# Loading W_qkv in the mixture's block and making its high parts on ScalarE instead of GpSimd

**Profile.** One profiled execution on the slowest core, in us unless ns is written; L12 is line 12 of the kernel. 1 busy time (PEld: TensorE's weight loads), 2 busy tenths in 40 slices (PEclk: granted clock), 3 DMA queues, 4 the chain that ended last, 5 costly groups with the idle time before them and its releaser, 6 DMA issues. The chain is left out here.

```text
span 2087.0 us, 26139 instructions
## 1 busy us (share of the span) xinstructions
PE 1878.1 (90%) x8776; PEld 1319.2 (63%) x8776; DVE 1153.5 (55%) x2604; ACT 789.1 (38%) x1516; POOL 490.8 (24%) x627
## 2 busy tenths in 40 slices
PE   6996999999865999689979999998989999999996
PEld 4564555555645777447855555554758888888885
DVE  5566666666575445294336666664754444444443
ACT  2243666666162455331005666665052112121110
POOL 0002334442512333110002334332501111111110
PEclk8987999999986999899988999999989999999998
DMA  7103334343452566791022434434330000000002
GB/s 285 61 1 78 90 88 118 86 105 94 182 230 87 193 209 213 259 354 36 1 49 54 108 85 98 102 83 126 140 138 1 30 31 31 31 0 30 31 1 81
DMA packets 73053, 209.75 MB, mean 101 GB/s; under 512 B 19168, under 2 KB 19808, under 8 KB 67680
## 3 DMA queue, kind: packets, MB, share of 16 engines
q1 hardware_dynamic: 66688, 187.71, 29.3%
q0 software_dynamic: 6240, 20.45, 2.9%
HBM read 113.48 MB, written 35.65 MB: 71 GB/s over the span
## 5 line engine op out<-in xcount | busy, mean ns | idle before, releaser
L1054 ACT ACTIVATE at_pt<-bank 128x512 f32<-128x512 f32 (+3 forms) x768 | 323.4, 496 | 207.4 <-PE bank L983 206.9
L1090 DVE CUSTOM_DVE_ANT_0 bank<-bank,neg_row 128x128 f32<-128x128 f32 (+3 forms) x512 | 241.8, 514 | 219.5 <-PE bank L948 219.4
L983 PE MATMUL bank<-at_qs,at_ks 128*128 128x512 f32 (+3 forms) x768 | 266.8, 387 | 28.7 <-ACT at_pt L1054 26.1
L973 PE MATMUL bank<-at_pt,at_ve 128*64 128x512 f32 (+3 forms) x1536 | 290.3, 499 | 0.0
L948 PE MATMUL bank<-at_ks,at_qs 96*128 96x512 f32 (+3 forms) x768 | 242.7, 374 | 37.3 <-DMA at_ks<-at_kh 34.4
L983 PEld LDWEIGHTS bank<-at_qs,at_ks 128*128 128x128 f32 x768 | 139.1, 191 | 172.0 <-issue 74.1
L883 POOL TENSOR_SCALAR_AFFINE_SELECT at_pt<-at_pt 128x256 f32<-128x256 f32 x256 | 110.3, 432 | 458.7 <-ACT at_pt L1054 456.9
L1924 PE MATMUL bank<-h_l1b_hi,ffn_whi 128*128 128x512 f32 x512 | 200.1, 391 | 8.1 <-DVE h_l1b_lo L2054 8.1
L1924 PE MATMUL bank<-h_l1b_hi,ffn_wlo 128*128 128x512 f32 x512 | 199.8, 390 | 0.0
L1924 PE MATMUL bank<-h_l1b_lo,ffn_whi 128*128 128x512 f32 x512 | 199.8, 390 | 0.0
L2066 POOL TENSOR_TENSOR ffn_hidlo<-ffn_hid,ffn_hidhi 128x512 fp32r<-128x512 f32 x64 | 82.6, 1290 | 474.7 <-ACT ffn_hidhi L1973 474.7
(11 more groups left out here) (317 smaller groups left out, 3356.2 us busy)
## 6 DMA issues: line engine op xcount, KB each, us to landing
moe_wo<-in_L_ffn_wo SPq DMA_DIRECT2D x39, 512.0 KB, 4.0
at_qs<-at_qh SPq DMA_DIRECT2D x128, 128.0 KB, 2.3
at_ks<-at_kh SPq DMA_DIRECT2D x128, 128.0 KB, 2.4
wmod<-in_L_wmod SPq DMA_DIRECT2D x12, 1024.0 KB, 11.2
at_ks<-at_kl SPq DMA_DIRECT2D x64, 128.0 KB, 2.4
at_qs<-at_ql SPq DMA_DIRECT2D x64, 128.0 KB, 2.3
k_l<-inverse SPq DMA_DIRECT2D x64, 128.0 KB, 2.7
moe_wi<-in_L_ffn_wi SPq DMA_DIRECT2D x8, 1024.0 KB, 7.9
```

The costliest lines, as they stand in the source:

```text
L973: mm = nc.tensor.matmul(POD[64 * a:64 * a + 64, at:QC], ve[p][:, tb, a, :], pt[s % PTS][:, a, at:QC], start=(tb == 0), stop=(tb == 4 * c + 3))
L983: nc.tensor.matmul(PS2[u % 3][:, at:QC], ks[p][:, a, tb * P:(tb + 1) * P], qs[p][:, a, c * QC + at:(c + 1) * QC], start=True, stop=True).t ...
L1054: nc.scalar.activation(pt[s % PTS][:, a, at:QC], PS2[u % 3][:, at:QC], ACT.Exp).then_inc(s_exp, 1)
L1090: nc.vector.tensor_tensor_reduce(out=here, in0=here, in1=t.neg_row[:, QC - n:QC], scale=-1.0, scalar=3e38, op0=ALU.add, op1=ALU.min, accum ...
```

**Timings so far.**

| what | us |
|---|---|
| median of three runs | 2088.73 |
| lowest and highest | 2084.09, 2092.99 |
| the profiled execution, its time | 2088.71 |
| its span | 2087.0 |
| busy: PE, DVE, ACT, POOL | 1878.1, 1153.5, 789.1, 490.8 |

**Computes.**

```python
h = _layernorm(x) * (1 + cb) + sb                      # layer 0
x = x + gb * _L0_ffn_ref(h, w_gate, wi_0, wi_1, wo)    # mixture, 8 experts, 2 for each token
h = _layernorm(x) * (1 + ca) + sa                      # layer 1
kqv = h @ Wqkv + bqkv                                  # x: [2, 1024, 512], Wqkv: [512, 1536]
...
hidden = fwht(_silu(h @ W1.T) * (h @ W3.T))            # later in layer 1
out = hidden @ W2.T
```

**Patch.** W_qkv's three transfers and that of its bias are issued in the mixture's block, behind those of W2's rows and ahead of the four saves of x. Its high parts are made in the same block by ScalarE, ahead of its five copies of mixed rows, and GpSimd's part of the norm's block is gone. The buffers of the bias, of the mixing matrix and of `new` move so that nothing overlaps, and the semaphores are made once for the whole kernel.

```diff
@@ layer_norm
-        @block.gpsimd
-        def _(pool):
-            if weights is not None:
-                for part in range(3):
-                    weights.high(nc.gpsimd, part)
@@ class QkvLoads
-        self.bias = t.at("bqkv", [P, 3 * KC], F32, 176)
+        self.bias = t.at("bqkv", [P, 3 * KC], F32, 180.5)
...
-        self.s_w, self.s_whi, self.s_wlo, self.s_bias = [sem(f"qkv_w{i}") for i in range(3)], sem("qkv_whi"), sem("qkv_wlo"), sem("qkv_bias")
+        self.s_whi, self.s_wlo, self.s_bias, *self.s_w = t.s_qkv
...
-    def high(self, pool, part):
-        pool.wait_ge(self.s_w[part], 16)
-        pool.tensor_copy(self.w_hi[:, part, :, :], self.w[:, part, :, :]).then_inc(self.s_whi, 1)
+    def high(self, act, part):
+        act.wait_ge(self.s_w[part], 16)
+        act.activation(self.w_hi[:, part, :, :], self.w[:, part, :, :], ACT.Copy).then_inc(self.s_whi, 1)
@@ class RowMixer
-        self.across = t.at("mix_across", [P, P], F32, 177)
+        self.across = t.at("mix_across", [P, P], F32, 176)
@@ sparse_experts
-    new = [t.at(f"moe_new{i}", [P, D], F32, W + 2 * i) for i in range(2)]
+    new = [t.at(f"moe_new{i}", [P, D], F32, W + 48.5 + 2 * i) for i in range(2)]
...
             mixer.load(sp)
+            qkv.load(sp, t)
             for g in range(NT // 4):
                 sp.wait_ge(s_add, 4 * g + 4)
...
+            for part in range(3):
+                qkv.high(nc.scalar, part)
             for u in range(mixer.FIRST):
                 mixer.keep(nc.scalar, psum[4 + u % 4], u)
@@ build
-        layer_norm(nc, ctx, t, sem, psum, x, h, 1, 0, "ln1a", tmp=64, stats_done=True, mixer=mixer, weights=qkv,
-                   prefetch=lambda: qkv.load(nc.sync, t))
+        layer_norm(nc, ctx, t, sem, psum, x, h, 1, 0, "ln1a", tmp=64, stats_done=True, mixer=mixer, weights=qkv)
```

More of the change, by code:

```diff
@@ L618, with __init__ @@
 class QkvLoads:
-    def __init__(self, t, sem):
+    def __init__(self, t):
         self.w = t.at("wqkv", [P, 3, KC, D], F32, 128)
-        self.bias = t.at("bqkv", [P, 3 * KC], F32, 176)
+        self.bias = t.at("bqkv", [P, 3 * KC], F32, 180.5)
         self.w_lo = t.at("qkv_wlo", [P, 3, KC, D], FR, 128)
         self.w_hi = t.at("qkv_whi", [P, 3, KC, D], FR, 152)
-        self.s_w, self.s_whi, self.s_wlo, self.s_bias = [sem(f"qkv_w{i}") for i in range(3)], sem("qkv_whi"), sem("qkv_wlo"), sem("qkv_bias")
+        self.s_whi, self.s_wlo, self.s_bias, *self.s_w = t.s_qkv
     def load(self, sp, t):
@@ L1389, in store, with sparse_experts @@
                      self.rows[:, u, :]).then_inc(self.s_st, 16)
-def sparse_experts(nc, t, sem, psum, moe, h, x, d_res, mixer):
+def sparse_experts(nc, t, sem, psum, moe, h, x, d_res, mixer, qkv):
     W, R = moe.WORK, moe.ROUTE
@@ L2230, in build @@
         t.s_mix = [ctx.enter_context(nc.semaphore(f"mix_{n}")) for n in ("across", "done", "ev", "st", "saved", "in0", "in1", "in2", "in3")]
+        t.s_qkv = [ctx.enter_context(nc.semaphore(f"qkv_{n}")) for n in ("whi", "wlo", "bias", "w0", "w1", "w2")]
         t.s_proj = [[ctx.enter_context(nc.semaphore(f"proj{layer}_{n}"))
@@ L2316, in build @@
         mixer = RowMixer(t, d["L1_ffn_W2"], d_turned)
-        sparse_experts(nc, t, sem, psum, moe, h, x, d_res, mixer)
+        qkv = QkvLoads(t)
+        sparse_experts(nc, t, sem, psum, moe, h, x, d_res, mixer, qkv)
         renew()
         h = region("h_l1a", 32, [P, B, KC, S])
-        qkv = QkvLoads(t, sem)
-        layer_norm(nc, ctx, t, sem, psum, x, h, 1, 0, "ln1a", tmp=64, stats_done=True, mixer=mixer, weights=qkv,
-                   prefetch=lambda: qkv.load(nc.sync, t))
+        layer_norm(nc, ctx, t, sem, psum, x, h, 1, 0, "ln1a", tmp=64, stats_done=True, mixer=mixer, weights=qkv)
         q_all, k_all = region("q_l1", 0, [P, B * KC, S]), region("k_l1", 64, [P, B * KC, S])
```

**After the run.** Change in run time: +0.26%.

| | kernel before | changed kernel |
|---|---|---|
| median of 20 runs, us | 2088.61 | 2093.55 |
| lowest and highest, us | 2084.09, 2092.99 | 2090.05, 2099.93 |
| span of the profiled execution, us | 2087.0 | 2088.3 |
| that execution's own time, us | 2088.71 | 2090.06 |

The ratio is 1.0026, 95% interval 1.0018 to 1.0035: 4.9 us longer between the medians, a small loss, a quarter of a percent, that stands clear of the scatter. The execution that left the changed kernel's trace (2090.06) is one of its shortest.

A forecast was written before the change was run, and what follows sets the result against it. Each block ends with its last engine, so only savings there count: mixture's block +3.7 us, norm -2.8, projection unchanged, sum +0.9 or 2089.6 us. Predicted 2089.5 us, range 2084 to 2094.5; same 0.93.

The forecast's parts named there:

- the prediction's own other case: Mixture's block: W_qkv lands early enough, so only the norm's saving is left, 2086 us; no separate chance given.
- The transfers are served in order, 2.5 us apart: Mixture's block: W_qkv's parts follow W2's last rows (near 909.7), landing near 912.3, 914.8 and 917.4.
- The feared case: Mixture's block: W_qkv shares the queue with the experts' outputs, sums wait its 7.6 us, 2097 us; slower overall 0.03.
- The five copies behind the high parts: Mixture's block: ScalarE's high parts end near 919.3, its five evictions near 922.3 instead of 918.6; block ends 3.7 us later.
- GpSimd's casts slow VectorE's subtractions: Norm: VectorE's second eight subtractions took 8.15 us during casts, the first 3.74; without casts 3.7 us expected.
- The norm's saving of 2.8 us: Norm: without casts ScalarE runs unbroken, losing its 2.82 us idle, so mixing and the block's end come 2.8 us earlier.

**Why the prediction was right, and which term was not.**

The prediction was that the mixture's block gets 3.7 us longer and the norm's 2.8 us shorter, 0.9 us in sum, "no change that can be measured". The time came out at 2093.55 us, 4.9 above the kernel before (ratio 1.0026, interval 1.0018 to 1.0035). It is within the range of 2084 to 2094.5, but only 1 us from its upper end, and the likeliest time, 2089.5, was 4 us too low. A change could be measured, so that sentence was wrong, and the range held partly by luck: only 2.0 of the 4.9 us are found in the trace of the changed kernel, and nothing in the forecast bounds the other 2.9. On another chip the loss was 2.9 us in all.

**The main cause.** The loss is that W_qkv was queued behind W2's rows, so it landed too late for ScalarE. Its three high parts of 1.91 us each ended at 918.4 us, and the five copies of mixed rows, which ScalarE could make from about 914 on, stood behind them. From the first mixing matmul to the end of the mixture's block it was 5.8 us before, and 9.9 and 9.6 in two traces of the changed kernel. Turning the two loads round, with all the rest of the change kept, brought it back to 5.8, took 6.0 us off the median (2088.38 to 2082.40 on one chip) and made the kernel faster than the one before (ratio 0.9989, interval 0.9979 to 0.9999, against 1.0020, 1.0007 to 1.0033, for the change). It is the prediction's own other case, W_qkv landing early enough: 2.8 us faster was forecast for it, 3.1 measured. Not tried was the other remedy, ScalarE's high parts behind its five copies.

**The transfers are served in order, 2.5 us apart (right).** The forecast was that the parts land near 912.3, 914.8 and 917.4, on the clock of the trace before. The high parts began at 911.35, 913.89 and 916.51 in a trace whose sums of the experts' rows begin 0.9 us earlier. The feared case, in which W_qkv holds up the experts' rows, did not come: TensorE's sums of these rows took 30.3 us before and 30.2 after. With W_qkv's load alone moved and GpSimd still making the high parts, they took 29.9.

**The five copies behind the high parts (right).** A block's end 3.7 us later was forecast. The two traces show +4.0 and +3.7 from the first mixing matmul on. Counted from the first sum of the experts' rows they show +4.0 and +2.9, because in the second the sums, which come ahead of the mixing, ran 0.9 us faster: TensorE's clock was at 0.50 at their start for 3.7 us instead of 5.5. What the forecast left out is small: the fifth mixing product waits for the first copy, so the last copy ended 3.3 us behind the last high part and not 3.0.

**GpSimd's casts slow VectorE's subtractions (right).** In the norm VectorE's second eight subtractions took 8.15 us before and 3.74 in the changed kernel. With only the load moved GpSimd's casts ran at the norm's start; they slowed the first eight instead (6.28 us), and the norm's part stayed at 21.9 us. TensorE's clock was at 1.00 through that norm, so the 3.1 us against the 18.8 of a norm without casts are the casts' alone. It is the casts that must go; an earlier load for them gains nothing. In the trace before, three of the subtractions took 1.81 to 2.11 us and the others 0.54, and each of the three ended 0.3 us behind one of the three casts. The Trainium skill ("SBUF — State Buffer", Who interferes with whom) says that GpSimd and a VectorE operation in a two-port mode share a port pair by an exclusive lock held for the whole instruction, and lists `tensor_scalar` among the operations that can enter such a mode. The trace agrees: one operation waits until a cast has ended, and the others are not slowed.

**The norm's saving of 2.8 us (mis-sized).** This term failed: 2.0 us in one trace and 0.5 in the other. The saving was worked out with TensorE's clock as before. But the wait for ScalarE left TensorE idle 2.86 us (3.44 in the second trace) and again up to the block's end, and its clock fell to 0.50. The norm's first eight mixing matmuls took 5.07 and 6.51 us instead of 3.67, and ScalarE's first eviction came 6.9 and 8.3 us after the norm's start instead of 5.9. In the two kernels where the norm began with the clock at full and without casts, by W_qkv's earlier load or by matmuls that fill TensorE's wait, the norm's part took 18.8 us, 2.9 less than before: the 2.8 was right for a clock that stays up. In the times the clock's share could not be confirmed: with the filling matmuls the median was 2088.44, without them 2088.38. The Trainium skill ("TensorE: Matmul & The Clock Gate", What's actually happening) describes this as a gate with two states that idle time closes and activity opens, in windows that run free of the kernel. The two traces of one kernel agree with it: in one the clock fell within the wait of 2.86 us, in the other only behind the longer one of 3.44.

**What stays open.** The stretch from the first sum to the start of the projection explains 2.0 to 2.3 us of a loss of 4.9 by the medians in one comparison and 2.9 in another. With the load alone moved the gap is 0.6 us in the stretch and 3.7 in the medians. Behind the stretch there is no place for it: from there to the end all eight traces took 1144.6 to 1146.4 us, 1145.8 in the kernel before. They differ ahead of it, where the instructions are the same in all of them: it begins between 872.6 and 885.7 us, and 8 us of that spread is there by the first product of the first attention (162.3 to 170.6 us). The buffers' new places and the semaphores alone gave +2.2 us with an interval of -0.4 to +5.0, and the kernel before against itself -1.3. Yet W_qkv's earlier load, with the same places and semaphores, left a surplus of only 0.8 us over its stretch. So neither a cost of 2 to 3 us ahead of the stretch nor scatter is excluded, and no trace shows such a cost.

**What to carry to other kernels.**

When work is moved onto an engine that has idle time, look at what stands behind it in that engine's order and when its data lands: here 5.7 us of ScalarE's work fitted into 40 us of idle time, and the wait for the last of three transfers made it cost about 4 us. Where two loads share a saturated queue, put first the one with more work behind it; here that order alone was worth 6.0 us. A wait of 3 us on TensorE cost 0.9 us more in one trace and 2.4 in another, through the clock, and the same matmuls ran in 5.07 and 6.51 us: how much differs from execution to execution. When two traces of one block differ, compare its pieces one by one: the sums, which the change does not touch, moved by 0.9 us with the clock alone.

**What the runs showed of the hardware.**

A single VectorE subtraction of 128x512 that met a running GpSimd cast took 1.5 to 2.11 us instead of 0.54, while the cast itself kept its 1.9 to 2.1 us; the sixteen `BATCH_NORM_AGGREGATE` beside a cast took 1.17 us, as without one. SyncE's issue of one of W_qkv's transfers into the full queue took 9.41 us, where 0.60 is usual here, and the first save of x was issued at 904.86 instead of 896.33; in the changed kernel it cost nothing, because the last save was issued by 918.2 and ScalarE's last copy ended at 921.7. With the load alone moved SyncE's last issue ended the block, 0.9 us later than ScalarE would have: an engine that only issues transfers can end a block when its queue is full.
